# Ten units of row maxima move from in front of the attention core into its first three turns

**Profiler page.** One profiled execution on the slowest core, in us unless ns is written; L12 is line 12 of the kernel. 1 busy time (PEld: TensorE's weight loads), 2 busy tenths in 40 slices (PEclk: granted clock), 3 DMA queues, 4 the chain that ended last, 5 costly groups with the idle time before them and its releaser, 6 DMA issues.

```text
span 1244.6 us, 22036 instructions
## 1 busy us (share of the span) xinstructions
PE 1225.4 (98%) x8074; PEld 858.9 (69%) x8074; DVE 820.9 (66%) x1943; ACT 602.3 (48%) x938; POOL 371.5 (30%) x551
## 2 busy tenths in 40 slices
PE   9999999999999998999999999999989999999999
PEld 7988888888888865444444444444436999888997
DVE  6655665665565489899999889899943444444442
ACT  6455352625253230666767667766666223332222
POOL 3243342423231420223222222223223223332223
PEclk9999999999999998999999999999999999999999
DMA  9021120202020475756665555564011111111100
GB/s 305 1 85 35 52 65 22 68 17 86 5 81 18 103 157 75 109 103 99 99 101 113 87 90 89 94 103 73 22 62 48 47 54 35 49 38 37 49 18 17
DMA packets 85939, 87.44 MB, mean 70 GB/s; under 512 B 16444, under 2 KB 68668, under 8 KB 85564
## 3 DMA queue, kind: packets, MB, share of 16 engines
q1 hardware_dynamic: 85640, 86.01, 32.0%
q10 hardware_dynamic: 192, 0.02, 0.0%
HBM read 51.75 MB, written 33.84 MB: 69 GB/s over the span
## 4 chain that ended last, share of the span: by engine, by line
PE 91%; DVE 4%; ACT 2%; issue 2%; DMA 1%; SPq 1%; POOL 1%; POOLq 0%; ACTq 0%; DVEq 0%
PE big L537 27%; PE bank L566 15%; PE bank L537 12%; PE bank L1785 12%; PE bank L1751 11%; PE big L1770 11%; DVE part_mx L1463 2%; PE bank L497 1%; PE bank L1748 1%; DVE X L1390 1%; ACT PT L1208 1%; DMA Vg<-v_groups 1%; PE bank L1793 0%; SPq L828 0%; PE big L518 0%
## 5 line engine op out<-in xcount | busy, mean ns | idle before, releaser
L1208 ACT ACTIVATE PT<-big 128x1024 f32<-128x1024 f32 (+3 forms) x384 | 296.7, 810 | 173.1 <-PE big L1770 171.6
L1463 DVE TENSOR_REDUCE part_mx<-bank 128x1 f32<-128x512 f32 (+2 forms) x518 | 328.1, 684 | 37.9 <-PE bank L1751 37.3
L602 ACT ACTIVATE silu<-big 128x512 f32<-128x512 f32 x127 | 75.9, 598 | 270.5 <-PE big L537 252.7
L1751 PE MATMUL bank<-K,Q 96*128 96x128 bf16 (+2 forms) x1280 | 199.3, 265 | 3.3 <-DVE part_mx L1463 2.4
L1770 PE MATMUL big<-Q,K 99*128 99x512 bf16 (+3 forms) x768 | 189.1, 330 | 3.6 <-ACT PT L1208 3.5
L1029 POOL TENSOR_SCALAR_AFFINE_SELECT PT<-PT 128x256 f32<-128x256 f32 x256 | 103.3, 407 | 293.6 <-ACT PT L1208 290.2
L1751 PEld LDWEIGHTS bank<-K,Q 96*128 96x128 bf16 x1280 | 98.2, 98 | 116.8 <-DVE part_mx L1463 50.6
L1785 PE MATMUL bank<-PT,Vg 128*32 128x512 f32 (+3 forms) x1536 | 164.5, 500 | 0.6 <-POOL PT L1029 0.2
L566 PE MATMUL bank<-wd_h,gT_h 128*128 128x256 f32 x512 | 147.2, 288 | 0.4 <-POOL gT_l L689 0.4
L566 PE MATMUL bank<-wd_h,gT_l 128*128 128x256 f32 x512 | 144.3, 282 | 0.0
L566 PE MATMUL bank<-wd_l,gT_h 128*128 128x256 f32 x512 | 144.1, 281 | 0.0
(11 more groups left out here) (238 smaller groups left out, 2132.4 us busy)
## 6 DMA issues: line engine op xcount, KB each, us to landing
Q<-q_parts SPq DMA_DIRECT2D x192, 64.0 KB, 4.9
K<-k_parts SPq DMA_DIRECT2D x96, 128.0 KB, 5.2
v_groups<-va SPq DMA_DIRECT2D x32, 256.0 KB, 2.4
Vg<-v_groups SPq DMA_DIRECT2D x16, 512.0 KB, 7.9
o_groups<-Osb SPq DMA_DIRECT2D x32, 256.0 KB, 2.3
o_in<-o_groups SPq DMA_DIRECT2D x128, 32.0 KB, 1.8
o_in<-o_sums SPq DMA_DIRECT2D x128, 32.0 KB, 1.8
X<-in_x SPq DMA_DIRECT2D x7, 512.0 KB, 9.5
```

Of the source, the lines that this page charges most:

```text
L602: act.activation(silu[:, j % 2, :], up_bank(f, c, j)[0], ACT.Silu).then_inc(f.silu_done.sem, 1)
L1208: act.activation(PT[:, h0:h0 + 2, 0:w], st[:, :, 0:w], ACT.Exp, scale=SCALE).then_inc(p_done.sem, 1)
L1463: dve.tensor_reduce(part_mx[:, g % 2, col:col + (nh - 1) * CT + 1:CT, slot], s, AX.X, ALU.max).then_inc(ring_free.sem, 1)
L1751: last = pe.matmul(s[:, j * nk * P:(j + 1) * nk * P], Q[g][0:PARTS, qt // CT, h0 + j, qt % CT * P:(qt % CT + 1) * P], K[g][0:PARTS, h0 + j ...
```

**Old kernel.**

| | before |
|---|---|
| time, median of 3 | 1245.91 us |
| profiled execution | 1246.3 us, span 1244.6 us |
| PE / DVE / ACT busy over the span | 98% / 66% / 48% |
| 480 to 500 us: PE busy, DVE busy, granted clock | 16.90 us, 17.20 us, 0.70 |
| 500 to 520 us: PE busy, DVE busy, granted clock, DMA share | 20.00 us, 16.52 us, 0.96, 0.95 |
| 540 to 560 us: PE busy, DVE busy, granted clock, DMA share | 19.96 us, 17.84 us, 1.00, 0.34 |

**Computes.**

```python
# x: (4, 1024, 256); 16 heads of 16; 4 memories
x = x + 0.5 * ffn(layernorm(x))
q, k, v = (layernorm(x) @ w.T for w in (w_q, w_k, w_v))
scores = einsum('bhqd,bhkd->bhqk', q, k) * 16 ** -0.5       # causal, softmax over k
local = softmax(where(causal, scores, -1e9)) @ v
out = g * memory_out(q) + (1 - g) * local                   # g = sigmoid(gate)
x = x + out @ w_o.T
x = x + 0.5 * ffn(layernorm(x))
```

**Modification.** The ten units of group 1 and the step `("maxrows", 0, 1)` leave `START`. Turn 0 then walks all 36 units of group 1 and three of group 2, turn 1 the other 33 and seven of group 3, turn 2 the other 29 and ten of the group behind it; later turns are as they were. The second `maxrows` of group 0 follows quad 1 of turn 0, and its rows are sent by SyncE, ahead of the loads of groups 2 and 3, no longer by ScalarE. The first `scores2` comes right behind the last memory sum, ahead of the last unit of group 0. ScalarE waits for the stores of the projections before its first exponential.

```diff
-def timeline(next1, next2):
+def timeline(next1, next2, lo=NU0, hi=NU0, opening=False):
...
-    walk1 = [(1, u) for u in range(NU0, NU)] * next1 + [(2, u) for u in range(NU0)] * next2
+    walk1 = [(1, u) for u in range(lo, NU)] * next1 + [(2, u) for u in range(hi)] * next2
...
-        if i == MAX0 and next1:
+        if i == MAX0 and next1 and lo == NU0:
             walk2.append(("maxrows", 1, 0))
+        if i == 1 and opening:
+            walk2.append(("maxrows", 0, 1))
...
-            elif units < RING:
+            elif units < RING and lo == NU0:
                 ready = 1e9
...
-            if units == min(NU - NU0 + RING, len(walk1)):
+            if lo < NU0 and units == NU0 - lo + RING:
+                walk2.insert(0, ("maxrows", 1, 0))
+            if units == min(NU - lo + RING, len(walk1)):
                 walk2.insert(0, ("maxrows", 1, 1))
...
+OPENING = (0, 3, 7, NU0, NU0)
...
-          + [("scores1", 0, u) for u in range(NU0 + RING, NU)] + [("scores1", 1, u) for u in range(RING)]
-          + [("maxrows", 0, 1)] + [("scores1", 1, u) for u in range(RING, NU0)])
+          + [("scores1", 0, u) for u in range(NU0 + RING, NU)])
...
@@ sync
+            max_rows(sp, 0, 0, 1)
             sp.wait_ge(am_done.sem, am_done.after(2 * B * BT - 1))
             load(0, 2)
...
@@ scalar
             max_rows(act, 0, 0, 0)
-            max_rows(act, 0, 0, 1)
             act.wait_ge(am_done.sem, am_done.after(2 * B * BT - 1))
+            for t in part_out:
+                act.wait_ge(t.sem, t.after(2 * CHUNKS - 1))
+            for t in va_out:
+                act.wait_ge(t.sem, t.after(CHUNKS - 1))
             exps(0, 0, 0)
...
@@ tensor
             pe.wait_ge(am_done.sem, am_done.after(2 * B * BT - 1))
-            start(START[(4 + BT) * EARLY:])
             scores2(0, 0, 0, 0)
             scores2(0, 0, 0, 1)
+            start(START[(4 + BT) * EARLY:])
             for b in range(B):
                 core_turn(b, b == B - 1)
```

More of the change, by code:

```diff
@@ L222, in numbered, with turns @@
     return out
-def turns(last):
-    return numbered([timeline(not last or g + 1 < GROUPS, not last or g + 2 < GROUPS) for g in range(GROUPS)], 0)
+def turns(last, opening=False):
+    ahead = OPENING if opening else (NU0,) * (GROUPS + 1)
+    return numbered([timeline(not last or g + 1 < GROUPS, not last or g + 2 < GROUPS, ahead[g], ahead[g + 1],
+                              opening and g == 0) for g in range(GROUPS)], -1 - NU0 if opening else 0)
 def count(turn_list):
     return sum(n is not None for steps in turn_list for _, _, n in steps)
+OPENING = (0, 3, 7, NU0, NU0)
 PER_BATCH = count(turns(False))
 _START = ([("scores1", 0, u) for u in range(NU0 + RING)] + [("maxrows", 0, 0)]
-          + [("scores1", 0, u) for u in range(NU0 + RING, NU)] + [("scores1", 1, u) for u in range(RING)]
-          + [("maxrows", 0, 1)] + [("scores1", 1, u) for u in range(RING, NU0)])
+          + [("scores1", 0, u) for u in range(NU0 + RING, NU)])
 EARLY = 3
-START = numbered([_START], -len(_START))[0]
+IN_FRONT = len(_START) + NU0 + 1
+START = numbered([_START], -IN_FRONT)[0]
 def ring_bank(n):
@@ L736, in ring_done @@
         def ring_done(b, n):
-            return ring_free.after(b * PER_BATCH + (n + len(START)))
+            return ring_free.after(b * PER_BATCH + (n + IN_FRONT))
         def max_rows(eng, b, g, i):
@@ L889, in core_turn @@
             def core_turn(b, last=False):
-                plan = turns(last)
+                plan = turns(last, b == 0)
                 for g in range(GROUPS):
@@ L1733, in next_bank @@
             def next_bank(b, n):
-                if ring_before(n) >= -len(START):
+                if ring_before(n) >= -IN_FRONT:
                     pe.wait_ge(ring_free.sem, ring_done(b, ring_before(n)))
```

**Forecast.** VectorE's maxima bound the kernel until 494.27 us, TensorE the core. Of 7.9 us gained, ten units cost about 3; a 4 to 5 us stall, 2 for seven units and half for refilling give 1248.4 us, range 1242 to 1254.

**Effect.** Run time went up by 1.1%.

The kernel after takes 1259.45 us (median of 4 runs, 1259.29 to 1260.37), against 1244.96 us for the kernel before in the runs beside it (1243.85 to 1248.07): the ratio is 1.011, with a 95% interval of 1.0094 to 1.0126. The change makes the kernel 14.5 us slower. The profiled execution took 1259.55 us, its span is 1257.8 us.

The account below looks back on a forecast made before the run.

Parts of the forecast that it names:

- push the loads: SyncE queue, early core: group 0's second-half rows go first, so the two loads start near 497 us instead of 486.36.
- the next group's rows: SyncE queue behind both loads: issued at about 516.5 to 518.5 us, arriving near 524, wanted near 519.5.
- the landing: Rows of the next group's first half, end of turn 0: 6.3 us to land, giving a 4 to 5 us stall.
- The clock: TensorE in the core: idle twice, it gets the lower clock again; 1251 us. Slower by over 0.3% had chance 0.38.
- the refilling: Behind the stall ending turn 0: refilling the exponentials adds about half a microsecond.
- The seven units in turns 1 and 2: Turns 1 and 2: the seven units of maxima left to them add 2 us.
- The gain at the front: Start of the core: first score matmul near 486.4 us instead of 494.27, 7.9 us earlier.

**Why the prediction was wrong.**

**The main cause.** The scores of a group can't start before the maxima's rows of its first half, three transfers of 4 KB, have landed. The kernel is slower by 14.5 us mainly because those of group 1 arrive too late: they were issued on SyncE's queue behind two group loads, at 515.39 to 517.18 us, took 12.7 us to land, and TensorE stood still for 10.72 us at the end of turn 0 (518.61 to 529.33), waiting for them. With these rows issued between the two loads and nothing else changed, the stall was gone and the kernel took 1249.27 us instead of 1259.45. Two shifts make the stall. The loads, which now follow the rows of group 0's second half, began 10.52 us later (496.88 against 486.36), and the rows behind them landed 10.92 us later (529.29 against 518.37). The scores wanted them 5.44 us earlier (518.61 against 524.05). In the kernel before they were 5.68 us early; now they are 10.7 us late. The rest of the account, up to the end of turn 3: 5.44 us gained by the early start, 10.72 lost in the stall, 2.74 behind it, 5.19 in the next two turns and 0.26 in turn 3, together a loss of 13.47 us.

**What the prediction had right.** It forecast that the rows of group 0's second half, now ahead of the loads, would push the loads from 486.36 to about 497 us (496.88 measured), that the next group's rows would then go out at 516.5 to 518.5 (515.39 to 517.18), and that they would be wanted near 519.5 and be missing (wanted at 518.61). The place of the loss, and its mechanism, were named.

**The term that failed: the landing.** The prediction took 6.3 us of landing for these rows and got a stall of 4 to 5 us. Measured were 12.7 us, 6.4 more, and a stall of 10.72. That difference turns a forecast of hardly any change into a loss. The 6.3 us was the median of two issues in the kernel before, 10.9 us behind the same two loads and 1.7 us where no load was under way; only the first was like the case to be forecast. This misreading makes 4.6 of the 6.4 us: with 10.9 us the prediction's own issue times give a stall of some 9 us (an estimate: the last row issued near 518, landed near 529, wanted near 519.5). The other 1.8 us are the difference between the two kernels.

The landing time belongs to what is still under way when the rows are issued, not to the rows. Rows of this kind landed 1.6 to 2.5 us behind the issue where no load was under way, 7.7 to 9.2 us behind it when only the first of the two loads stood ahead of them, and 10.8 to 13.1 when both did. Counted from the start of the two loads the time is nearly the same each time: the last row landed 32.0 us behind it in the kernel before (486.36 to 518.37), 32.4 in the kernel after (496.88 to 529.29), and 31.7 where only the route of the other rows was changed (494.14 to 525.84). The issue of the two loads took 18.5 us in the kernel after (496.88 to 515.35), but their transfers some 32 (to 528.7, where the last value load, issued at 514.92, landed), so what was issued behind them found a backlog of some 13 us.

**It is not the queue's order alone.** With the rows of group 0's second half given back to ScalarE's queue, and the loads early again, the stall at the end of turn 0 disappeared, and the fifth quad of turn 0, which needs these rows, waited 10.61 us instead, because the last row, on a queue that had nothing else to carry, landed 13.6 us after its issue among the loads; the time was 1259.43 us. The Trainium skill, in "DMA: Bandwidth & Descriptors", section "Queues, rings and completion order", says that SyncE's and ScalarE's queues are rings on the same 16 transfer engines and not engines of their own; the 13.6 us agree with that. The same section of the Trainium skill says that each engine takes turns between the queues that have work for it, a packet at a time. From that I would have expected a lone row to pass the loads; two of the three rows, at 8.7 and 9.0 us, did come ahead of a value load issued before them, which took 13.1, but the third did not. Why it did not is not shown.

**The clock was set aside as a rival and came.** The prediction gave a second fall of TensorE's clock as the way to 1251 us. During the idle 10.72 us the granted clock fell to 0.50, and it stayed there until about 535 us: eight products with the values, of 512 columns each, took 1.93 us where the next eight took 1.06. That is the lower of the clock's two levels, 1.2 instead of 2.4 GHz. Group 1's first scores were 5.28 us late, the end of turn 0 was 8.02 us late: 2.74 us went to the low clock and to refilling the chain of exponentials, where half a microsecond was allowed for the refilling. It came with the stall: with the rows between the loads the clock stayed at 1.00 there.

**The seven units in turns 1 and 2.** The change leaves seven more units of maxima to turns 1 and 2. Forecast 2 us, measured 2.40 and 2.79 us, 5.19 together. TensorE's own work rose by 1.3 and 1.1 us (29.28 and 29.07 us busy, 27.96 before), as forecast; the low clock has little part in it, as the granted clock was 0.99 and 1.00 over the two turns. The waits were missing from the sum: 1.1 and 1.6 us in scattered pieces, for the masked diagonal units on VectorE, for GpSimd's masks (0.30 and 0.86 us) and for the last maxima ahead of a transpose. With most of the maxima of two groups cut to a quarter of their columns and the rows between the loads, turn 2 was shorter by 0.55 us only than with whole maxima, so VectorE's time for a whole unit isn't its main price there; turn 1 can't be compared, because the clock fell in that run.

**The gain at the front.** Forecast 7.9 us, measured 5.93. The last memory sum itself came 2 us later in the profiled run: between 455 and 460 us, ahead of the code that was changed, the granted clock was 0.68 (1.00 before). The kernel before with only the route of the rows changed shows a similar fall, 0.91 between 440 and 460, and the one with ScalarE's rows none; it isn't shown that the change makes it.

**Would the early core have paid?** With the rows between the loads the traced execution is 6.04 us ahead at the end of turn 0, and 0.63 us behind at the end of turn 2: the moved units and one more wait for rows, of 1.58 us, eat the early start. Over ten executions this kernel is 0.21% slower than before (interval 0.09 to 0.32%). The trace doesn't hold that loss: it is of the fastest of the ten, with 1246.3 us and a span of 1244.6 us, the same as the traced kernel before. The four executions at a mean granted clock of 0.999 took 1246.30 to 1249.63 us, the six at 0.996 or 0.997 took 1248.87 to 1250.68; where the clock fell in those six is not shown.

**What to carry to other kernels.**

A small transfer that something waits for must be priced with the loads that are under way when it is issued: list what the queues were given and what has not landed, and take the landing time of the one transfer in the old trace that stood behind the same loads. A median over a few issues may be a time that none of them took: here 6.3 us lay between 1.7 and 10.9. When a stage is moved earlier, look at every transfer that it waits for, and ask which of them move the other way; here the rows landed 10.9 us later and the scores wanted them 5.4 us earlier, while the rows' new route alone, with the core where it was, cost only 0.23%. And moving a small transfer to another queue does not take it out of the loads' way.

**What was not expected of the hardware.**

Rows of the same 4 KB landed between 1.6 and 13.6 us after their issue. Two loads issued in 18.5 us (496.88 to 515.35) were under way until 528.7. And the opening of the core runs at different clocks. In the kernel before the granted clock was 0.50 from 490 to 500 us, behind a wait of 2.24 us, and in the kernel after 1.00. In runs of nearly the same code it differs too: between 480 and 500 us the granted clock was 1.00 in the kernel after and with the rows between the loads, and 0.83 with the rows by ScalarE and with the shortened maxima, where the first half of turn 0 ended 3.24 us later than without the shortening (503.44 against 500.20 us), though nothing of turn 0's order was changed.
